# TensorE's fillers put ahead of the wait for the identity matrix, and more of them before layer 0

### What does this kernel compute?

```python
# The core of the reference (x: 4 x 1024 x 128, fp32)
def ffn(x, k0, k1, k2, s0, s1, s2):        # k* are booleans; True is +1, False is -1
    h = jnp.concatenate([x, -x], axis=-1)
    h = s0 * _conn_dense(k0, h)            # 256 -> 512
    h = jax.nn.relu(h) * 2
    h = s1 * _conn_dense(k1, h)            # 512 -> 512
    h = jax.nn.relu(h) * 2
    return s2 * _conn_dense(k2, h)         # 512 -> 128

def attn(x, Wq, bq, Wk, bk, Wv, bv, Wo, bo):
    q, k, v = x @ Wq.T + bq, x @ Wk.T + bk, x @ Wv.T + bv
    qk = jnp.einsum('bsd,btd->bst', q, k)
    theta = 0.5 + 0.2 * jax.nn.sigmoid(qk) + 0.15 * jnp.tanh(qk) + 0.1 * jax.nn.relu(qk)
    return jnp.einsum('bst,btd->bsd', jax.nn.softmax(theta, axis=-1), v) @ Wo.T + bo

x = x + 0.5 * ffn(_layernorm(x))
x = x + attn(_layernorm(x))
x = x + 0.5 * ffn(_layernorm(x))
```

### What was edited?

Eleven fillers stand in front of the wait for the identity matrix, which GpSimd makes; there were thirteen, behind it. The product that widens s follows at once. Behind it stand 22 fillers in place of 14, behind the transposes of group 0 nine in place of six, and behind those of group 1 four in place of three. In all there are 46 fillers in place of 36. No other engine's list changes.

```diff
--- before.py
+++ after.py
@@ -1003,14 +1003,14 @@
                     nc.tensor.matmul(bank[WARM_BANK][:, 0:P], zeros[:], zeros[:], start=True, stop=True)
 
             pe.wait_ge(zeros_done, 1)
+            keep_warm(11)
             pe.wait_ge(ident_done, 1)
-            keep_warm(13)
             widen_scales()
-            keep_warm(14)
+            keep_warm(22)
             transpose_x(0, free=s_copied[0])
-            keep_warm(6)
+            keep_warm(9)
             transpose_x(1)
-            keep_warm(3)
+            keep_warm(4)
             layer_0(0, 1, HI)
             layer_0(0, 0, HI)
             layer_0(1, 0, HI, free=x_lo[0])
```

### Where does the old version spend its time?

The page is one execution under the profiler, slowest core; times in us unless marked ns, Lnnn a source line. Parts: engine busy times, 40 slices in busy tenths (PEclk is TensorE's granted clock), DMA queues, the critical chain, the costliest instruction groups (busy, mean ns, idle before and its releaser), DMA issues.

```text
span 75.0 us, 1573 instructions; the slowest of 8 cores (72.0 to 75.0 us)
## 1 busy us (share of the span) xinstructions
PE 69.7 (93%) x504; PEld 62.7 (84%) x504; DVE 53.8 (72%) x161; ACT 38.3 (51%) x86; POOL 13.8 (18%) x37
## 2 busy tenths in 40 slices
PE   1989799999999999999999999999999999999950
PEld 1867699999999999999744775699799999999950
DVE  2099939798535746897689999999979497291670
ACT  0062614627153540636469999989853822553400
POOL 4004850038600000440044000000000016400000
PEclk9999999999999999999999999999999999999999
DMA  0899000000000000000000000000000000000003
GB/s 4 154 213 270 24 0 0 0 9 0 4 0 0 0 0 9 0 0 0 0 0 0 0 4 9 0 0 0 0 0 0 0 0 13 0 0 0 0 3 137
DMA packets 1963, 1.60 MB, mean 21 GB/s; under 512 B 291, under 2 KB 1700, under 8 KB 1956
## 3 DMA queue, kind: packets, MB, share of 16 engines
q1 hardware_dynamic: 1682, 1.38, 7.3%
q10 hardware_dynamic: 274, 0.13, 0.7%
HBM read 1.25 MB, written 0.26 MB: 20 GB/s over the span
## 4 chain that ended last, share of the span: by engine, by line
PE 81%; DVE 6%; ACT 5%; issue 3%; POOL 1%; DVEq 1%; POOLq 0%; ACTq 0%
PE bank L905 31%; PE bank L888 11%; PE bank L979 9%; PE bank L917 7%; PE bank L997 5%; PE bank L987 4%; PE bank L963 2%; ACT tanh_f L411 2%; PE bank L1003 2%; DVE w_raw L538 2%; PE bank L947 2%; ACT tanh_h L404 1%; PE bank L971 1%; PE bank L954 1%; PE bank L923 1%
## 5 line engine op out<-in xcount | busy, mean ns | idle before, releaser
L905 PE MATMUL bank<-h,w 128*128 128x256 f32 x192 | 27.5, 288 | 0.0
L905 PEld LDWEIGHTS bank<-h,w 128*128 128x128 f32 x192 | 24.8, 191 | 0.1
L369 ACT ACTIVATE h<-bank 128x512 fp32r<-128x512 f32 x12 | 7.1, 601 | 12.9 <-PE bank L905 12.9
L621 DVE SCALAR_TENSOR_TENSOR h<-bank,h 128x512 fp32r<-128x512 f32 x12 | 7.9, 682 | 5.1 <-ACT h L364 5.1
L627 DVE SCALAR_TENSOR_TENSOR h<-bank,h 128x512 fp32r<-128x512 f32 x12 | 8.2, 687 | 4.8 <-ACT h L369 4.7
L364 ACT ACTIVATE h<-bank 128x512 fp32r<-128x512 f32 x12 | 6.7, 596 | 4.2 <-PE bank L888 4.0
L997 PE MATMUL bank<-v_ones,p_t 128*128 128x130 f32 x64 | 8.6, 279 | 0.0
L997 PEld LDWEIGHTS bank<-v_ones,p_t 128*128 128x128 f32 x64 | 7.8, 190 | 0.1
L917 PE MATMUL bank<-h,w 128*128 128x256 f32 x40 | 7.9, 291 | 0.0
L979 PE MATMUL bank<-key_t,query_t 128*128 128x512 f32 x16 | 7.7, 602 | 0.0
L289 POOL TENSOR_TENSOR token_scale<-ffn_mean_var,eps_mhalf 128x2 f32<-128x2 f32 x6 | 1.6, 265 | 26.1 <-DVE ffn_mean_var L614 26.1
(11 more groups left out here) (97 smaller groups left out, 100.6 us busy)
## 6 DMA issues: line engine op xcount, KB each, us to landing
x_sb<-x_dram SPq DMA_DIRECT2D x2, 128.0 KB, 3.2
k_u<-k_dram SPq DMA_DIRECT2D x1, 256.0 KB, 4.8
x_sb<-x_dram SPq DMA_DIRECT2D x1, 256.0 KB, 5.2
w_raw<-w_dram SPq DMA_DIRECT2D x1, 256.0 KB
out_dram<-x_sb SPq DMA_DIRECT2D x2, 128.0 KB, 1.7
k_u<-k_dram ACTq DMA_DIRECT2D x1, 128.0 KB, 4.1
k_u<-k_dram SPq DMA_DIRECT2D x1, 64.0 KB, 4.6
s_row<-s_dram ACTq DMA_DIRECT2D x1, 0.0 KB
```

Source lines behind the costliest of these rows:

```text
L369: nc.scalar.activation(out_ap, z, ACT.Relu).then_inc(h2_hi.sem, 1)
L621: nc.vector.scalar_tensor_tensor(low, z, 0.0, high.bitcast(F32), ALU.max, ALU.subtract).then_inc(h1_lo.sem, 1)
L905: last = nc.tensor.matmul(bank[Z2_BANK[g, p]][:, i * PAIR:(i + 1) * PAIR], w1[:, t, 2 * p + i, :], h1[:, slot(g), part, t, :], start=(half ...
```

### What were the times without the change?

| | |
|---|---|
| median of 3 runs | 76.95 us (76.84 to 76.97) |
| the profiled execution's own time | 76.78 us |
| its span on the slowest core (core 3) | 75.0 us |
| spans of cores 0 to 7 | 72.0, 74.7, 74.1, 75.0, 74.6, 74.6, 73.5, 74.6 us |
| TensorE (matmul) busy, core 3 | 69.7 us (93%) |
| VectorE busy | 53.8 us (72%) |
| ScalarE busy | 38.3 us (51%) |
| GpSimd busy | 13.8 us (18%) |
| TensorE's share of the chain that ended last | 81% |
| granted clock of TensorE in all 40 slices | nine tenths or more |

### What happened to the run time?

Run time went down by 3.7%.

The changed kernel takes 74.02 us (median of 4 runs, 73.81 to 74.11), the kernel before 76.90 us beside it (4 runs). The ratio is 0.9632, with a 95% interval of 0.9596 to 0.9669: 2.9 us less. The profiled execution took 74.05 us. Its spans are 71.3, 71.7, 72.1, 71.7, 71.4, 72.3, 72.0 and 71.2 us on cores 0 to 7. Before, they went from 72.0 to 75.0; now they lie within 1.1 us of each other, and the best core has gained little (71.2 against 72.0).

A forecast was written before the change was run, and what follows sets the result against it. The prediction took the net to be bound by TensorE, whose pace the change could move: 76.95 - 2.4 + 0.8 = 75.35 us. It forecast 75.3 us, range 74.2 to 76.7.

The forecast's parts named there:

- The pace: TensorE around layer 0: unbroken work moves the step to its upper clock level from 13.5 to near 8.6 us, minus 2.4 us.
- waits and a late core: Waits on VectorE and a core that still steps late to the upper pace: about 0.5 us added.
- the step that failed: Start of layer 0: fillers overrun x and push layer 0 back, about 0.3 us added.
- the widening would come earlier: Head of TensorE's list: the widening of s comes up to 0.6 us earlier if s has landed; no term in the sum.
- The rival: s arrives late, leaving a hole; step stays at 13.5 us on one core, layer 0 0.6 us later: 77.55 us; slower 0.11.

### Why was the prediction right about the pace and wrong about the start of layer 0?

**Main cause.** The start of layer 1 on the latest core sets the time (the rest takes 62.1 to 62.6 us on every core of every profiled execution), and it fell from 12.54 to 9.93 us. Two causes carry this, of about equal size. One: TensorE's work is unbroken from the widening of s on until its pace doubles (from 250 to 145 ns per product of layer 0), which now happens before or at the start of layer 0 on all cores; with the added fillers alone, and the widening at its old time, the kernel took 75.23 us against 76.95, 1.7 us less. The other: the widening of s stands 0.8 us earlier, and VectorE's statistics, xc and w_raw come earlier with it; with the order alone, and no added fillers behind the widening, it took 75.44 us, 1.5 us less. The first gain is known to about 0.5 us and the second to 0.7. Their sum is 3.2 us; the change measured 2.9 (76.90 to 74.02).

**The pace: right in kind, a little too large.** The prediction read the half pace of layer 0 as TensorE at its lower clock level and put the doubling near 8.6 us instead of 13.5. After, the ten first products take 1.44 to 1.58 us on all cores against 2.48 to 2.50 on seven of eight before, so it came sooner than forecast, by about 7.7 us at the latest; one core has run its 22 fillers in 2.27 us instead of 2.53, so the rise falls within them there. The prediction gave this 2.4 us, less 0.5 for waits and a late core: 1.9. The fillers alone measured 1.7, with the meeting of VectorE and GpSimd still in place. The 2.4 were too many: the prediction took 118 ns for a product at the upper pace, which is the chain's share of a group of four that itself takes 0.72 us. From the start of layer 0 to the second group of four products of layer 1, core 3 took 5.05 us before (8.43 to 13.48) and 3.04 after (7.08 to 10.12): 2.0 us. The Trainium skill says in "TensorE: Matmul & The Clock Gate", section "What's actually happening", that the throttled state is the default and activity releases it. The trace agrees: 119 ns for a filler of 128 columns while it is held, and 145 instead of 250 ns for a product of layer 0 once it is released.

**The start of layer 0: the step that failed.** The prediction added 0.3 us because fillers would overrun x and push layer 0 back. It moved forward instead: 8.43 us to 7.08 on core 3, and 8.62 to 7.64 on the latest core. The prediction saw that the widening would come earlier (by up to 0.6 us; it was 0.8) but gave that no term. VectorE's list has the signs in front of the first statistics, and the x of group 0 had landed: the statistics started at 4.23 us only because the signs ended then, and start at 3.41 to 3.80 now. The x of group 1 then sets the limit on the slowest core, where the chain after begins with its transfer. With the order alone the kernel took 1.5 us less. The overrun was there, but small: from the second pair of xc to the start of layer 0 it takes up to 1.51 us, against 1.31 with the order alone and the old number of fillers. With minus 1.0 us (the latest core's start of layer 0) in place of plus 0.3, the prediction's own sum gives 76.95 - 2.4 + 0.5 - 1.0 = 74.05 us against 74.02 measured. That it comes so close is partly luck, as the 2.4 were too many. But this term is the larger part of the distance, and its sign was wrong.

**The meeting with GpSimd: not seen.** The prediction allowed about 0.5 us for waits on VectorE and a late core, and had no term for what GpSimd does to VectorE. In the kernel before, six of eight cores had one operation of VectorE at about twice its time or more (w_raw 1.52 us in place of 0.68 on core 3, xc 1.15 to 1.35 us in place of 0.48 on five others); after, none has. With GpSimd's large weight operation held back and nothing else changed, the kernel before took 75.62 us instead of 76.95, and no xc or w_raw was long. The Trainium skill, "SBUF — State Buffer", section "Who interferes with whom", says that GpSimd shares a pair of SBUF ports with VectorE, which some of VectorE's instructions use, and that in VectorE's 2-port modes the one that issues first has the pair for the whole instruction while the other is blocked. The trace agrees: the xc pair that met GpSimd's operation (ended at 7.65 us) lasted to 7.73. With the added fillers there as well, holding GpSimd back made the slowest core no faster (ratio 0.9783 against 0.9781 with the fillers alone). There, layer 1 started by 9.96 us on seven cores, and at 10.69 on one core whose pace rose late. So what the meeting costs once the fillers are there stays open.

**The rival: did not happen.** The slower outcome needed s to arrive late and leave a hole. With no filler in front of it, the widening started as s landed, at 2.04 to 2.30 us on the eight cores; in the changed kernel it starts at 2.26 to 2.29, right behind the fillers. Without the front fillers the kernel took 74.11 us, so they are worth at most a little in most executions. One execution of four took 76.28 us there, none of the changed kernel's four over 74.11; the reason stays open.

### What carries over to other kernels?

At the start of a kernel, divide TensorE's groups by their counts on every core: the latest core to double its pace sets the time, and with holes of about half a microsecond between fillers and real work it came up to 6 us later here than in the changed kernel (13.5 us against 7.7 at the latest). Before pricing a moved instruction, follow what stands behind its consumer in the consumer's own list; here a three-column product held up VectorE's whole chain. And when one operation has twice its usual time on some cores only, look at what the neighbour engine was doing before taking it as its cost.

### What was unexpected in the hardware?

- The same instructions reach the upper pace at different moments: in the kernel before, core 0 by 7.6 us (ten products in 1.45 us), core 3 near 13.5 us. Their lists run alike up to 7.0 us, and the granted clock is shown as 1.00 on both in every stretch up to 14 us. Only the pace of the groups shows it.
- Once reached, the upper pace outlasted a hole: with the fillers alone, core 6 stood idle for 1.20 us in front of the second transposes and then took 1.44 us for the ten products. Before it is reached, holes of 0.5 us went with seven cores of eight still at 250 ns per product when layer 0 began.
- Unbroken work doesn't fix the moment. With the added fillers, the old time of the widening and GpSimd held back, seven cores took 1.45 to 1.57 us for the ten products, and one, with no wait longer than 0.1 us before them, 1.98.
- The gains of the two causes nearly add (1.5 and 1.7 us, 2.9 together), though both act in front of the same instruction: one moves where layer 0 starts, the other how long it takes.
- A single wait on GpSimd, which adds no work and takes none away, made the kernel before 1.3 us faster, although GpSimd is busy for 18% of the span.
